# The second layer's experts in two halves of the batches, each with a list of its own

**Profile.** One profiled execution on the slowest core, in us unless ns is written; L12 is line 12 of the kernel. 1 busy time (PEld: TensorE's weight loads), 2 busy tenths in 40 slices (PEclk: granted clock), 3 DMA queues, 4 the chain that ended last, 5 costly groups with the idle time before them and its releaser, 6 DMA issues. The chain is left out here.

```text
span 1171.1 us, 14984 instructions
## 1 busy us (share of the span) xinstructions
PE 886.5 (76%) x4244; PEld 569.5 (49%) x4244; DVE 883.8 (75%) x1786; ACT 631.4 (54%) x1407; POOL 738.1 (63%) x508
## 2 busy tenths in 40 slices
PE   7897869887987788753899836597988978449920
PEld 4343334334433434333899713365665767339920
DVE  5797999799989999967676655685896878465512
ACT  3877635874577467316344313746467684246610
POOL 0889799888998999712666476365432443037646
PEclk8899979997989898965999958697998977569975
DMA  5544444444534445350233312111101020142323
GB/s 155 185 126 135 149 144 166 140 144 155 166 132 144 163 161 180 99 184 13 69 87 86 73 51 69 47 31 55 40 18 47 28 74 19 48 171 73 71 66 97
DMA packets 90905, 118.95 MB, mean 102 GB/s; under 512 B 12508, under 2 KB 48804, under 8 KB 90696
## 3 DMA queue, kind: packets, MB, share of 16 engines
q1 hardware_dynamic: 84168, 104.34, 28.3%
q0 software_dynamic: 6656, 13.64, 4.9%
HBM read 103.70 MB, written 14.25 MB: 101 GB/s over the span
## 5 line engine op out<-in xcount | busy, mean ns | idle before, releaser
L695 POOL TENSOR_TENSOR ma_bu<-ma_u,ma_row_b 128x1024 f32<-128x1024 f32 x128 | 298.5, 2359 | 9.7 <-DVE ma_u L896 8.0
L415 PE MATMUL y_ps<-ma_h,ident 128*128 128x512 f32 x512 | 259.0, 645 | 26.6 <-POOL ma_h L705 21.5
L570 ACT ACTIVATE decay_ps<-ma_delta,negA 128x512 f32<-128x512 f32 x256 | 172.6, 687 | 82.8 <-DVE ma_h L790 79.9
L1228 POOL DMA_INDIRECT s_rows<-xs,take x112 | 129.4, 1155 | 138.0 <-POOLq L950 84.9
L415 PEld LDWEIGHTS y_ps<-ma_h,ident 128*128 128x128 f32 x512 | 102.2, 207 | 160.1 <-issue 114.0
L1581 POOL TENSOR_TENSOR mi_dec<-mi_dec,mi_gm 128x512 f32<-128x512 f32 x32 | 40.7, 1273 | 132.0 <-DVE mi_gm L2046 111.0
L1245 PE MATMUL s_up_ps<-s_xt,s_w 128*128 128x128 f32 x896 | 120.8, 279 | 1.9 <-ACT s_xt L1272 1.7
L780 DVE TENSOR_TENSOR_SCAN decay_ps<-decay_ps,ma_carry,ma_bu 128x512 f32<-128x512 f32 x88 | 110.2, 1273 | 11.2 <-issue 8.4
L790 DVE TENSOR_TENSOR ma_h<-decay_ps,ma_row_c 128x512 f32<-128x512 f32 x176 | 117.7, 669 | 0.0
L1245 PEld LDWEIGHTS s_up_ps<-s_xt,s_w 128*128 128x128 f32 x896 | 111.4, 195 | 2.5 <-issue 2.5
L705 POOL TENSOR_TENSOR ma_h<-ma_h,ma_row_c 128x1024 f32<-128x1024 f32 x40 | 97.1, 2427 | 20.6 <-DVE ma_h L780 18.8
(11 more groups left out here) (324 smaller groups left out, 1774.4 us busy)
## 6 DMA issues: line engine op xcount, KB each, us to landing
ma_row_b<-bc_rows SPq DMA_DIRECT2D x128, 256.0 KB, 3.7
ma_row_c<-bc_rows SPq DMA_DIRECT2D x128, 256.0 KB, 3.4
mi_cs<-cs_rows SPq DMA_DIRECT2D x32, 256.0 KB
ys<-s_outs SPq DMA_DIRECT2D x28, 256.0 KB
w<-in_experts SPq DMA_DIRECT2D x1, 4112.0 KB, 14.7
w<-in_experts SPq DMA_DIRECT2D x1, 3072.0 KB, 10.8
xs<-rows SPq DMA_DIRECT2D x4, 512.0 KB, 3.4
out<-X SPq DMA_DIRECT2D x8, 256.0 KB
```

The source lines that it names most:

```text
L415: mm = pe.matmul(y_ps[:, j, :], m.ident[:], h[g % HS][:, j, :], start=False, stop=True, skip_group_check=True)
L570: act.activation(decay[s % DS][:], delta[b % 2][:, j, col(c)], ACT.Exp, scale=m.negA0[:, j, n:n + 1]).then_inc(decay_done, 1)
L695: pool.tensor_tensor(bu[g % BUS][:], u[b % 2][:, :, col(c)], both(row_b[g % BS]), ALU.mult).then_inc(bu_done, 1)
L1228: pool.indirect_dma_start(rows[s % ROWS][:], None, m.xs[layer], bass.IndirectOffsetOnAxis(ap=m.take[:, s:s + 1], axis=0)).then_inc(fetched ...
```

**Old kernel.**

| What | Value |
|---|---|
| median of three runs | 1172.93 us |
| time of the profiled execution | 1172.91 us |
| its span in the trace | 1171.1 us |
| mean granted TensorE clock | 0.846 of full speed |
| PE busy | 886.5 us (76%) |
| VectorE (DVE) busy | 883.8 us (75%) |
| ScalarE (ACT) busy | 631.4 us (54%) |
| GpSimd (POOL) busy | 738.1 us (63%) |

**Task.**

```python
h = _layernorm(x) * (1 + ca) + sa
x = x + ga * _L1_attn_ref(h, ...)      # projections, convolution, chunked state space,
                                       # gating, rms norm, out projection, residual, layer norm
h = _layernorm(x) * (1 + cb) + sb
x = x + gb * _L1_ffn_ref(h, ...)

def _L1_ffn_ref(x, gate_w, gate_b, expert_bias, w1, b1, w2, b2):
    gate_logits = jnp.einsum('bsd,ed->bse', x, gate_w) + gate_b + expert_bias
    top_idx = jnp.argmax(gate_logits, axis=-1)
    out = jnp.zeros_like(x)
    for e in range(8):
        mask = (top_idx == e)[..., None].astype(x.dtype)
        h = jax.nn.relu(jnp.einsum('bsd,df->bsf', x, w1[e]) + b1[e])   # 128 -> 512
        y = jnp.einsum('bsf,fd->bsd', h, w2[e]) + b2[e]                # 512 -> 128
        out = out + mask * y
    return out
```

**Modification.** The list, the experts and the final sum of layer 1 move into `middle`'s block. Batches 0 and 1 are the first half, batches 2 and 3 the second; each half has a list of 23 slots (16 and 7), so there are 46 slots. The first list is made during the steps of batch 3. The loop of steps ends four steps into the round after batch 3, and the rest of batch 3's norm, its logits and the second list are done between the first slots. The results of the first half are fetched between the row fetches of the second half's slots, and those of the second half behind them. The weights of layer 1's experts are loaded in four parts during the steps of batch 3, into memory that the loop's buffers for even batches used. The core of the diff:

```diff
-SLOTS = tuple(c * TILES + NE for c in CHOICES)
+WAVES = 2
+WAVE_TILES = TILES // WAVES
+WAVE_SLOTS = WAVE_TILES + NE - 1
+SLOTS = (CHOICES[0] * TILES + NE, WAVES * WAVE_SLOTS)
 WIDTH = (3 * F0, 2 * F1 + F1 // P + P)
-LATE = (80, 112)
+LATE = (80, 160)
...
-def middle(nc, m):
+def middle(nc, a, m):
...
     ROUNDS = range(NBATCH + 2)
+    STEPS = [(b, s) for b in range(NBATCH + 1) for s in range(BT) if (b, s) < (NBATCH, 4)]
...
+    FIRST_LIST = (3, 3), (3, 5), (3, 5), (3, 6), (4, 0), (4, 1)
+    LAST_NORM = 1, 2, 4, 6, 9
+    SECOND_LIST = 10, 12, 13, 14, 17, 18
+    FIRST_SUM = WAVE_SLOTS + 8 + 8
...
-        row_ps = psum("row")[0:BT * HEADS, 0:P]
+        list_ps = psum("row")
+        row_ps = list_ps[0:BT * HEADS, 0:P]
+        ahead_ps, total_ps = list_ps[:, 0:WAVE_TILES * NE], list_ps[:, P:P + WAVE_TILES * NE]
+        take_ps, last_lg_ps = list_ps[:, 2 * P:2 * P + WAVE_SLOTS], list_ps[:, 3 * P:3 * P + BT * NE]
+        bank_of = lambda key: pre[0] if key in last_keys else pre[place[key] % 2]
+        xt_ps, up_ps, out_ps = [gs_ps, pre[1]], y_ps, [tr_ps, o_ps]
...
+        w1_flat = m.w[1][:].rearrange("p e f -> p (e f)")
+        early = lambda first, size: w1_flat[:, first:first + size]
+        fetched_rows = [[early((2 * i + k) * COL, COL).rearrange("p (t d) -> p t d", t=GROUP) for k in range(2)]
+                        for i in range(FETCH)]
+        xbc0 = [early((2 * FETCH) * COL + j * SEQ, SEQ) for j in range(COL // P)]
+        raw0 = early(2 * FETCH * COL + COL // P * SEQ, PAD + SEQ)
...
+        place_bytes = 4 * WIDTH[1] + 16
+        w = [overlay(f"w{i}", [P, WIDTH[1]], F32, at + i * place_bytes) for i in range(WS)]
+        at += WS * place_bytes
+        ht = [overlay(f"ht{i}", [P, FB * P], F32, at + i * 4 * FB * P) for i in range(HS)]
+        at += HS * 4 * FB * P
...
+        at_spot = overlay("at_spot", [P, WAVE_TILES, P], F16, at)
+        in_slot = overlay("in_slot", [P, WAVE_TILES, WAVE_SLOTS], F16, at + 2 * WAVE_TILES * P)
...
+        expert_outs = [overlay(f"expert_outs{i}", [P, GROUP, P], F32, at + i * 4 * COL) for i in range(2)]
...
-                sp.dma_start(m.xs[1][n * SEQ:(n + 1) * SEQ, :].rearrange("(t p) d -> p t d", p=P),
-                             m.rows[:, tiles(n), :]).then_inc(m.rows_stored, 16)
+                v, first_of = divmod(n * SEQ, TOKENS // WAVES)
+                sp.dma_start(m.xs_wave[v][first_of:first_of + SEQ, :].rearrange("(t p) d -> p t d", p=P),
+                             m.rows[:, tiles(n), :]).then_inc(normed_stored(n), 16)
+
+            def load_experts(i):
+                two_of = slice(2 * i, 2 * i + 2)
+                sp.wait_ge(yd_done, 2 * (NBATCH - 1) * BT)
+                sp.dma_start(m.w[1][:, two_of, 0:WIDTH[1] - P], a["experts1"][:, two_of, :]).then_inc(m.late, 16)
+
...
+            def store_experts(g):
+                lo, hi = stores[g]
+                sp.wait_ge(out_read, before + hi)
+                v, base = divmod(lo, WAVE_SLOTS)
+                sp.dma_start(m.ys_wave[v][base * P:(base + hi - lo) * P, :].rearrange("(q p) d -> p q d", p=P),
+                             expert_outs[g % 2][:, 0:hi - lo, :]).then_inc(expert_stored[g % 2], 16)
...
-            for b in ROUNDS:
+            for b in range(NBATCH):
...
+                    if b == NBATCH - 1 and 2 <= s < 6:
+                        load_experts(s - 2)
+            load_bias()
+            store_normed(NBATCH - 2)
+            for g in range(wave_stores):
+                store_experts(g)
+                if g == 1:
+                    store_normed(NBATCH - 1)
+            for g in range(wave_stores):
+                store_experts(wave_stores + g)
+                if g >= 2:
+                    store_sums(g - 2)
+            for G in range(wave_stores - 2, SUMS):
+                store_sums(G)
+            sp.wait_ge(out_stored, 16 * SUMS)
...
-            for b in ROUNDS:
+            for b in range(NBATCH):
...
+            def fetch_row(s, ahead):
+                if s >= ahead:
+                    pool.wait_ge(turned, before + s - ahead + 1)
+                pool.indirect_dma_start(rows_in[s % ROWS][:], None, m.xs_wave[s // WAVE_SLOTS], bass.IndirectOffsetOnAxis(
+                    ap=m.take[:, s:s + 1], axis=0)).then_inc(row_fetched[s % ROWS], 16)
+
+            def fetch_sum(t):
+                G = t // GROUP
+                if t % GROUP == 0 and G >= len(sum_rows):
+                    pool.wait_ge(sum_done, 2 * (G - len(sum_rows) + 1))
+                pool.indirect_dma_start(sum_rows[G % len(sum_rows)][:, t % GROUP, :], None, m.ys_wave[t // WAVE_TILES],
+                                        bass.IndirectOffsetOnAxis(ap=m.where[:, 0, t:t + 1], axis=0)
+                                        ).then_inc(sum_fetched[G % len(sum_rows)], 16)
+
+            def wait_stored(v):
+                for r in range(2):
+                    pool.wait_ge(expert_stored[r], 16 * (stores_before + len(range(r, (v + 1) * wave_stores, 2))))
+
+            pool.wait_ge(listed, before + 1)
+            pool.wait_ge(m.rows_stored, 16 * (NBATCH + NBATCH // 2))
+            for s in range(WAVE_SLOTS):
+                fetch_row(s, AHEAD_ROWS)
+            pool.wait_ge(listed, before + 2)
+            pool.wait_ge(late_stored, 16 * (NBATCH // 2))
+            for s in range(WAVE_SLOTS, WAVE_SLOTS + ROWS):
+                fetch_row(s, ROWS)
+            wait_stored(0)
+            for t in range(WAVE_TILES):
+                if WAVE_SLOTS + ROWS + t < slots:
+                    fetch_row(WAVE_SLOTS + ROWS + t, ROWS)
+                fetch_sum(t)
+            wait_stored(1)
+            for t in range(WAVE_TILES, TILES):
+                fetch_sum(t)
...
+            def count_ranks(v):
+                pe.wait_ge(chosen_done, lists + v + 1)
+                pe.wait_ge(listed, before + v)
+                flat = chosen[:].rearrange("p t e -> p (t e)")
+                pe.matmul(ahead_ps, m.beforeb[:], flat, start=True, stop=True)
+                pe.matmul(total_ps, m.onesb[:], flat, start=True, stop=True).then_inc(counted, 1)
+
+            def take_rows(v):
+                pe.wait_ge(marked, lists + v + 1)
+                for t in range(WAVE_TILES):
+                    mm = pe.matmul(take_ps, at_spot[:, t, :], in_slot[:, t, :], start=(t == 0), stop=(t == WAVE_TILES - 1))
+                mm.then_inc(taken, 1)
+
+            def turn_rows(s):
+                pe.wait_ge(row_fetched[s % ROWS], 16 * (rows_before + s // ROWS + 1))
+                if s == 0:
+                    pe.wait_ge(lg_read, NBATCH - 1)
+                    pe.wait_ge(rms_var, 2 * NBATCH)
+                if s == 1:
+                    pe.wait_ge(piece_read, place[last_keys[0]])
+                if s >= 2:
+                    pe.wait_ge(turn_read, before + s - 1)
+                pe.transpose(xt_ps[s % 2][:, 0:P], rows_in[s % ROWS][:], m.ident[:]).then_inc(turned, 1)
+
+            def widen(s):
+                pe.wait_ge(copied, before + s + 1)
+                pe.wait_ge(turn_read, before + s + 1)
+                if s >= 2:
+                    pe.wait_ge(ht_done, before + s - 1)
+                for f in range(FB):
+                    mm = pe.matmul(up_ps[s % 2][:, f * P:(f + 1) * P], w[s % WS][:, f * P:(f + 1) * P], xt[s % 2][:],
+                                   start=True, stop=True)
+                mm.then_inc(up_done, 1)
+
+            def narrow_rows(s):
+                pe.wait_ge(ht_done, before + s + 1)
+                if s >= 2:
+                    pe.wait_ge(out_read, before + s - 1)
+                for f in range(FB):
+                    mm = pe.matmul(out_ps[s % 2][:, 0:P], ht[s % HS][:, f * P:(f + 1) * P],
+                                   w[s % WS][:, F1 + f * P:F1 + (f + 1) * P], start=(f == 0), stop=(f == FB - 1))
+                mm.then_inc(out_done, 1)
 
             def overlap(T):
                 b = T // BT
...
+                if (b, s) == FIRST_LIST[1]:
+                    count_ranks(0)
+                if (b, s) == FIRST_LIST[4]:
+                    take_rows(0)
+
+            for i in range(slots + 3):
+                if i < slots:
+                    turn_rows(i)
+                if 1 <= i < slots + 1:
+                    widen(i - 1)
+                if i >= 3:
+                    narrow_rows(i - 3)
+                if i in (LAST_NORM[3], LAST_NORM[3] + 1):
+                    piece(("n11", NBATCH - 1, i - LAST_NORM[3]))
+                if i == LAST_NORM[4]:
+                    logits(NBATCH - 1)
+                if i in (LAST_NORM[4], LAST_NORM[4] + 1):
+                    piece(("back11", NBATCH - 1, i - LAST_NORM[4]))
+                if i == SECOND_LIST[1]:
+                    count_ranks(1)
+                if i == SECOND_LIST[4]:
+                    take_rows(1)
 
         @block.scalar
         def _(act):
             def read_piece(key):
                 i = place[key]
...
+            apply(NBATCH - 1)
```

(165 more changed lines are left out.)

340 lines of the change are left out of this document (185 added, 155 removed).

**Outcome.** Change in run time: +0.46%.

| What | Before | After |
|---|---|---|
| median time | 1171.92 us (42 runs) | 1176.90 us (42 runs) |
| lowest, highest | 1165.65, 1179.62 us | 1168.76, 1186.90 us |
| profiled execution, its span | 1172.91, 1171.1 us | 1168.5, 1166.7 us |
| mean granted TensorE clock | 0.846 | 0.863 |
| PE, DVE, ACT, POOL busy | 76, 75, 54, 63% | 77, 76, 54, 63% |

The ratio of the times is 1.0046, with an interval of 1.0031 to 1.0061: about half a per cent slower. The prediction had 1154 us with 1171 as its upper end.

A forecast was written before the change was run, and what follows sets the result against it. It took TensorE to bound the expert loop, GpSimd's fetches the second half's slots and the end: slot 0 near 1013, first results stored 1071, pairs done 1115, then 9, 20 and 8 us to a 1152 span. Predicted 1154 us, 1138 to 1171.

The forecast's parts named there:

- The first list inside the mixing loop: Mixing loop, where VectorE is nearly full: half of the old list's 17 us plus small operations, about 9 us more.
- The experts were to start 3 us after the last layer norm's shift: Start of the expert loop: 3 us for weights and the last norm on ScalarE, slot 0 near 1013.
- From the first slot to the point where GpSimd may go on fetching rows: Expert loop from slot 0 near 1013 until the first half's results are stored, about slot 28, at 1071; 58 us.
- the 5 us for VectorE's norm and second list: First part of the expert loop: 5 us added because VectorE's copy and read leave only 0.8 us a slot.
- its pairs of row fetch and result fetch: Second half's slots: GpSimd needs 2.9 us a pair against TensorE's 1.87; 15 pairs, 44 us, from 1071 to 1115.
- nine us were to drain the last slots: End of the expert loop, after GpSimd's pairs at 1115: 9 us to drain the last slots and store them.
- The tail: End of the kernel: 16 result fetches take 20 us; landing, adding and storing take 8.
- The way to a slower kernel that was named: Expert loop: TensorE drops to 1.2 GHz, 25 slots cost up to 1.9 us more each; near 1186 us.
- The chance of 0.70 for faster: Whole kernel: faster by over 1% 0.70, within 1% 0.20, slower by over 1% 0.10.

**Why the prediction was wrong.**

The main cause: beside the second half of the slots GpSimd issues two indirect fetches a slot, mostly 1.25 us apart, and while it does, the signals with which TensorE hands its results to ScalarE and VectorE come up to 16 us late, where 0.02 us is usual. With the first half's results loaded by plain DMAs from SyncE instead (and no index), the second half of the slots took 41.5 us where the changed kernel took 64.1, and the kernel ran at 0.9876 of before instead of 1.0046; no transposition's signal was late beside these loads. The same DMAs issued by GpSimd in plain form, again without the index, gave 41.1 us. With the indirect ones kept but placed behind all the row fetches it took 54.9. So some 13 of the 22.6 us are left even when the order is mended, and go only with the indirect form; the other 9 go with the alternation of row and result fetches, which probably paces the slots and spreads the late ones over more of them; no run shows these two apart. That the clock fell to half beside this followed on TensorE's idle times: beside the plain loads, where it worked without a break, its granted clock was 1.00, and its eight matmuls took 2.04 us for 1.06 after waits of 4.7 to 7.1 us.

The forecast's sum for the whole kernel, piece by piece, counted from the copy of batch 1's logits (a span 19 us shorter was forecast, one 3.7 us longer was measured: 22.7 us off, by chance near the other 22.6):

- The first list inside the mixing loop was to cost 9 us. It cost 10.2. Right.
- The experts were to start 3 us after the last layer norm's shift. The first widening matmul came after 3.7. Right: this is 38.6 us less than before.
- From the first slot to the point where GpSimd may go on fetching rows (the first half's results stored), 58 us were forecast and 68.3 measured: 10.3 too few. The term that was sized too small is the 5 us for VectorE's norm and second list. The list alone is worth 6.8 us, measured by leaving it out (one execution each, in a stretch that took 65.2 to 68.3 us in five profiles with the list); it comes in bursts (one operation of 2.28 us among them) that VectorE's copy of the next weights has to wait for. The rest of the 10.3 us was not isolated. Part of it lies beside a burst of eight row fetches 1.25 to 1.64 us apart, where transpositions signalled up to 4.4 us late and two slots of 1.9 us took 8.3 us together, but no run takes that burst away.
- From there GpSimd was to need 44 us for its pairs of row fetch and result fetch. It needed 45.7. Near, but by luck: a pair cost it 2.6 us and not the 2.9 of the forecast, and 5.0 us of waits on TensorE's progress made up for that. And the time of the end is not GpSimd's.
- Then nine us were to drain the last slots. This is the step that failed. GpSimd stood 19 us between its last fetch of the pairs and the first result fetch of the second half, because TensorE was not just behind it but a full ring of eight slots behind. The forecast took for granted that TensorE would follow at GpSimd's pace since its own work is 1.87 us a slot; with its signals held back, it got through 50 matmuls in one stretch of 20 us, where 182 fit in.
- The tail, 16 result fetches and the last additions, was to take 28 us and took 26.7. Right.

These differences (1.2, 0.7, 10.3, 1.7, 10.0 and -1.3) add up to the 22.6.

The way to a slower kernel that was named, TensorE at 1.2 GHz for 25 slots, did not happen either: the granted clock was 1.00 from 1020 to 1040 us, 0.91 from there to 1080, and 0.81 in the worst stretch, where TensorE was idle over half of the time. The chance of 0.70 for faster rested on the belief that GpSimd's fetches could delay the slots in one way only, by arriving late.

The Trainium skill, in "SBUF — State Buffer", section "Who interferes with whom", says "DMA never contends with a compute engine". The runs show late signals and no contention at the memory itself, but its practical reading, that TensorE is safe beside DMAs, holds here for plain DMAs (12.00 of 12.00 us busy at 163 GB/s) and not beside indirect ones issued back to back.

What stays open is how the indirect fetches do it. The runs show that it is neither the traffic, nor GpSimd being busy, nor plain DMAs from its queue. TensorE's signals are held back, not its work: three signals that stand for 17 matmuls, at least 1.9 us of work, came within 0.22 us. Whether the results themselves lay ready long before, the trace does not tell. Nor did a run keep the index and be rid of the delay for all sixteen result fetches: with eight of them spaced out, no signal was late by more than 0.4 us beside those, and a transposition's was by 4.8 us beside the rest.

The Trainium skill, in "Perfetto Trace Analysis", section "Summary: the profiler window per engine type", lists TensorE's reported end as an estimate, and the propagation of its semaphore as hidden from the profile. The trace bears out the second: a transposition whose recorded end is 1081.76 us signalled at 1091.68 and was copied at 1091.70, by an engine that had been free for 4.56 us. Where nothing holds a signal back, it comes within 0.02 us of the estimated end.

**What to carry to other kernels.**

When a gather is moved beside work that keeps TensorE full, count not only what its issuing engine can do but what the others do meanwhile: idle time "remote" (the profile's word for a releaser that it can't find) or "issue" on TensorE's readers while GpSimd issues indirect DMAs every 1.25 us is likely a cost of the gather, and it appears under the lines of the readers. Compare the start of a reader with the recorded end of what it reads, since "remote" shows only a part. Put the fetches that a slot waits for first, leave the others for a stretch without matmuls, or load with plain DMAs whatever needs no index. And before crediting a stage that is taken off the path, look at what the next stage will share with the work that moves in beside it: here 38.6 and 19.5 us were gained as planned, and a loop 51.6 us longer took them back.

**What the runs showed of the hardware.**

- Indirect DMAs of GpSimd issued back to back, mostly 1.25 us apart, hold TensorE's signals back: by up to 16 us in the changed kernel, and up to 10.9 us for a transposition with all row fetches placed first. At 1.9 us apart, as before has them beside its slots, TensorE kept to 1.87 to 1.90 us a slot, and its transpositions signalled 0.01 to 0.02 us after their recorded ends. With additions of 0.62 us between them (1.9 to 2.7 us apart) it was the same; right after, back to back again, a transposition's signal was 4.8 us late.
- TensorE goes on working meanwhile: three signals for 17 of its matmuls, recorded from 1092.08 to 1096.03, came within 0.22 us of the signal ahead of them. The other engines' own signals stayed within 0.02 us of their ends (a copy of ScalarE 1091.98 and 1091.99, a sum of VectorE 1082.70 and 1082.72).
- Plain DMAs of the same 64 KB from GpSimd cost it 0.65 us each (16 in 10.44 us), indirect ones 0.95 and 0.30 between them, and only the indirect ones had the effect.
- A short burst does less, and it need not be of result fetches: eight row fetches for slots, 1.2 to 1.7 us apart at the first half's end, delayed transpositions' signals by up to 4.1 us in the kernel with plain DMAs by GpSimd, where "remote" came to only 1.2 us, and by up to 4.4 us in the changed one. In before, eight row fetches back to back at the start of its expert loop delayed one transposition's signal by 1.7 us.
- After 4.7 to 7.1 us of idle time eight matmuls took TensorE 2.04 us for 1.06 (after 3.4 us once 1.23), and with all row fetches placed first one stretch of 8 us had a granted clock of 0.50. So a long wait is paid for again in the slot behind it.
- The Trainium skill, in "DMA: Bandwidth & Descriptors", section "SWDGE vs HWDGE vs iDMA", puts direct and indirect DMAs of GpSimd on one path, with descriptors that its cores compute. The runs show that the two forms differ in what they do to their neighbours: 41.1 us for the second half of the slots with the plain form, 54.9 with the indirect one in the same place.
